# Squares on three engines, and q's angles as two 32-row products side by side

## The diff under test

The squares of eight units go to VectorE, of four to GpSimd, of four to ScalarE, which squares a unit right behind the sines of the next one. The rows of `stk` are laid out by head first (32 rows for each of the four heads), so that q's angles of one head use 32 rows; the two heads of a unit are two products with different rows and different banks. The subtraction of turns for q's units is cut into four products of 32 columns, except for unit 15. `parts` is written twice, once for each part of the projection, and read in one transfer. The copy of kv into its padded form comes right behind the rounding of unit 12; the router's ranks and its base move by one step. The projection's high and low parts are selected by a mask, in more steps of setup.

```diff
-POOL_SQ = (1, 3, 4, 6, 8, 10, 12)
+POOL_SQ = (1, 3, 8, 12)
+ACT_SQ = (7, 9, 11, 14)
+DVE_SQ = tuple(u for u in range(UNITS) if u not in POOL_SQ + ACT_SQ)
...
             def write(b, side):
-                dst = parts_dram[b, side].rearrange("i r n -> r i n")
-                sp.dma_start(dst, parts[:, side, :, :].bitcast(F32)).then_inc(s["parts_out"], 16)
-                hold(sp, "parts_out", 32, b, 16 * side + 16)
+                for j in range(PARTS):
+                    for i in range(PARTS):
+                        sp.dma_start(parts_dram[b, side, :, j, i], parts[:, side, i, :].bitcast(F32))\
+                            .then_inc(s["parts_out"], 16)
+                hold(sp, "parts_out", 32 * SPL, b, 16 * SPL * (side + 1))
             def read(b, side, hg):
-                rows = parts_dram[b, side].rearrange("i (d h) n -> (i d) (h n)", d=DH)
-                src = rows[:, hg * G * LEN:(hg + 1) * G * LEN].rearrange("r (g n) -> r g n", g=G)
-                half = PARTS * DH * G
-                for j in range(PARTS):
-                    sp.dma_start(stk[j * half:(j + 1) * half, side, hg, :].bitcast(F32), src).then_inc(stk_in[side][hg], 16)
+                rows = parts_dram[b, side].rearrange("(a g) j i d n -> a (g j i d) n", a=HG)
+                sp.dma_start(stk[:, side, hg, :].bitcast(F32), rows[hg]).then_inc(stk_in[side][hg], 16)
...
             def angles(b, ph, u):
                 else:
                     for t in range(2):
-                        mm = pe.matmul(a[:, t * 512:(t + 1) * 512], proj_stk[:, 2 * half + t, :],
-                                       stk[:, 1, hg, :], start=True, stop=False, skip_group_check=True)
+                        g = 2 * half + t
+                        rows = slice(g * PADH, (g + 1) * PADH)
+                        mm = pe.matmul(a[:, t * 512:(t + 1) * 512], proj_stk[rows, g, :], stk[rows, 1, hg, :],
+                                       start=True, stop=False, skip_group_check=True)
...
             def reduce_turns(b, ph, u):
+                tiles = [slice(32 * i, 32 * i + 32) for i in range(G)] if HALF <= u < UNITS - 1 else [slice(0, P)]
                 for t in range(2):
-                    mm = pe.matmul(ang[:, slot(ph, u), t * 512:(t + 1) * 512], negi[:, :],
-                                   turns[:, u % 2, t * 512:(t + 1) * 512], start=False, stop=True,
-                                   skip_group_check=True)
+                    for cols in tiles:
+                        mm = pe.matmul(ang[cols, slot(ph, u), t * 512:(t + 1) * 512], negi[:, cols],
+                                       turns[:, u % 2, t * 512:(t + 1) * 512], start=False, stop=True,
+                                       skip_group_check=True)
...
+            def square(b, u):
+                if u % UNITS not in ACT_SQ:
+                    return
+                wait(act, "sines", UNITS, b, u + 1)
+                f = feats[:, u % HALF, 1, :]
+                act.activation(f, f, ACT.Square).then_inc(s["sq_a"], 1)
...
                     sines(b, ph, u)
+                    if not (first and u == 0):
+                        square(b, u - 1)
...
-            BEFORE_ROUND = ((6, moments), (10, take_logits), (13, move_base))
-            AFTER_ROUND = ((5, residual), (10, largest))
-            AFTER_SQUARE = ((5, statistics), (10, which), (12, take_ranks), (13, slot_numbers))
+            BEFORE_ROUND = ((6, moments), (10, take_logits))
+            AFTER_ROUND = ((5, residual), (10, largest), (12, take_ranks), (12, move_base))
+            AFTER_SQUARE = ((5, statistics), (10, which), (13, slot_numbers))
...
                     if u == 11:
                         kvT_evac(b)
+                    if u == 12:
+                        kv_evac(b)
...
-                    if u == 12:
-                        kv_evac(b)
```

More of the change, by code:

```diff
@@ L51 @@
 N_WLOADS = 12
-N_SETUP = 4
+N_SETUP = 5
 BO_STEPS = 10
-POOL_SQ = (1, 3, 4, 6, 8, 10, 12)
+POOL_SQ = (1, 3, 8, 12)
+ACT_SQ = (7, 9, 11, 14)
 TURN = 1.0 / (2.0 * math.pi * math.sqrt(DH))
@@ L90, in slot, with before @@
     return (UNITS * phase + u) % RING
-def before(u, pool):
-    return sum((x in POOL_SQ) == pool for x in range(u))
+DVE_SQ = tuple(u for u in range(UNITS) if u not in POOL_SQ + ACT_SQ)
+def before(u, whose):
+    return sum(x in whose for x in range(u))
 def build(nc, x, proj, Wq, bq, Wk, bk, Wv, bv, Wo, bo, W1, b1, W2, b2, Wr, br,
           c_ident, c_negi, c_mask, c_iota, c_base, c_tile, c_tri, c_tok, c_pad, out):
-    parts_dram = nc.dram_tensor("parts_dram", [BATCH, 2, PARTS, P, LEN], F32).ap()
+    parts_dram = nc.dram_tensor("parts_dram", [BATCH, 2, HEADS, PARTS, PARTS, DH, LEN], F32).ap()
     routed_dram = nc.dram_tensor("routed_dram", [(EXP + 1) * REGION, XW], F32).ap()
@@ L117, in build @@
         mask = sb("mask", [P, G])
+        is_part = sb("is_part", [P, PARTS])
         w_raw = sb("w_raw", [P, 4, P])
@@ L123, in build @@
         bqk = sb("bqk", [2, P])
-        bqk_p = sb("bqk_p", [2, P])
         bqk_t = sb("bqk_t", [P, 2])
@@ L129, in build @@
         pr = sb("pr", [STK, FEAT])
-        pr_part = sb("pr_part", [STK, FEAT], F32R)
+        pr_high = sb("pr_high", [STK, FEAT], F32R)
+        pr_part = sb("pr_part", [STK, FEAT])
         proj_stk = sb("proj_stk", [STK, G, FEAT], F32R)
@@ L249, in build @@
             "raw_T", "raw_ev", "pad_ok", "setup", "sel_0", "sel_ok", "sel_mm", "sel_ev",
-            "angles", "rounded", "reduced", "sines", "sq_v", "sq_p",
+            "angles", "rounded", "reduced", "sines", "sq_v", "sq_p", "sq_a",
             "xT_mm", "xT_ev", "q_mm", "q_ev", "k_mm", "k_ev", "v_mm", "v_ev", "split", "parts_out",
@@ L371, in _ @@
             sp.dma_start(w_raw[:, 1, :], Wq).then_inc(s["qv_in"], 16)
-            for q in range(SPL):
-                sp.dma_start(pr[q * DH * G:(q + 1) * DH * G, :], proj.unsqueeze(1).broadcast_to([DH, G, FEAT]))\
-                    .then_inc(s["proj_in"], 16)
+            sp.dma_start(pr[:, :], proj.unsqueeze(0).broadcast_to([G * SPL, DH, FEAT])).then_inc(s["proj_in"], 16)
             sp.dma_start(w_raw[:, 2, :], Wv).then_inc(s["qv_in"], 16)
@@ L510, in _ @@
             pe.transpose(raw_bank[0][:, 0:P], w_raw[:, 0, :], ident[:, :])
-            pe.wait_ge(s["pad_ok"], 1)
-            pe.transpose(raw_bank[0][:, P:P + 2], bqk_p[:, :], ident[0:2, 0:2]).then_inc(s["raw_T"], 1)
+            pe.wait_ge(s["bias_in"], 32)
+            pe.transpose(raw_bank[0][:, P:P + 2], bqk[:, :], ident[0:2, 0:2]).then_inc(s["raw_T"], 1)
             def x_T(b, *free):
@@ L544, in wo_turn @@
             def wo_turn():
-                pe.wait_ge(s["pad_ok"], 2)
+                pe.wait_ge(s["pad_ok"], 1)
                 pe.wait_ge(s["xT_ev"], 2)
@@ L569, in angles @@
                 elif u == 0:
-                    wait(pe, stk_in[0][0], 16 * PARTS, b, 0)
+                    wait(pe, stk_in[0][0], 16, b, 0)
                 elif half == 0:
-                    wait(pe, stk_in[side][hg], 16 * PARTS, b, 16 * PARTS)
+                    wait(pe, stk_in[side][hg], 16, b, 16)
                 wait(pe, "sines", UNITS, b, u - RING + 1)
@@ L590, in reduce_turns @@
                 wait(pe, "rounded", UNITS, b, u + 1)
+                tiles = [slice(32 * i, 32 * i + 32) for i in range(G)] if HALF <= u < UNITS - 1 else [slice(0, P)]
                 for t in range(2):
-                    mm = pe.matmul(ang[:, slot(ph, u), t * 512:(t + 1) * 512], negi[:, :],
-                                   turns[:, u % 2, t * 512:(t + 1) * 512], start=False, stop=True,
-                                   skip_group_check=True)
+                    for cols in tiles:
+                        mm = pe.matmul(ang[cols, slot(ph, u), t * 512:(t + 1) * 512], negi[:, cols],
+                                       turns[:, u % 2, t * 512:(t + 1) * 512], start=False, stop=True,
+                                       skip_group_check=True)
                 mm.then_inc(s["reduced"], 1)
             def squared(b, u):
-                wait(pe, "sq_v", UNITS - len(POOL_SQ), b, before(u + 1, False))
-                wait(pe, "sq_p", len(POOL_SQ), b, before(u + 1, True))
+                wait(pe, "sq_v", len(DVE_SQ), b, before(u + 1, DVE_SQ))
+                wait(pe, "sq_p", len(POOL_SQ), b, before(u + 1, POOL_SQ))
+                wait(pe, "sq_a", len(ACT_SQ), b, before(u + 1, ACT_SQ))
             def kv_product(b, u, *free):
@@ L865, in proj_evac @@
                 wait(act, "split", 2, b, side - 1)
-                wait(act, "parts_out", 32, b, 16 * side - 16)
+                wait(act, "parts_out", 32 * SPL, b, 16 * SPL * (side - 1))
                 act.activation(parts[:, side, 0, :], misc[:, bank, :], ACT.Identity,
@@ L940, in body @@
                     sines(b, ph, u)
+                    if not (first and u == 0):
+                        square(b, u - 1)
             sequences(body)
+            square(BATCH, -1)
             act.activation(warm[:, :], zero_t[:, :], ACT.Sigmoid)
```

(31 more changed lines are left out.)

## The program it belongs to

```python
def _fourier_kernel(x, proj_mat):                       # x: b, 512, 16 heads, 8
    p = jnp.einsum('blhd,dm->blhm', x, proj_mat) / math.sqrt(D_HEAD)
    return jnp.concatenate([jnp.cos(p), jnp.sin(p)], axis=-1) / math.sqrt(D_KMAP)
q = (x @ Wq.T + bq).reshape(Bv, Lv, N_HEAD, D_HEAD)
k = (x @ Wk.T + bk).reshape(Bv, Lv, N_HEAD, D_HEAD)
v = (x @ Wv.T + bv).reshape(Bv, Lv, N_HEAD, D_HEAD)
q_prime = _fourier_kernel(q, proj_mat)
k_prime = _fourier_kernel(k, proj_mat)
kv = jnp.einsum('blhm,blhd->bhmd', k_prime, v)
out = jnp.einsum('blhm,bhmd->blhd', q_prime, kv)
...
x = _layernorm(x + out @ Wo.T + bo)        # then the experts and a second layer norm
```

## Where the time went without the edit

| | before |
|---|---|
| median of 3 runs | 525.64 us (525.46 to 525.82) |
| profiled execution: time, span | 526.61 us, 524.8 us |
| TensorE busy | 475.4 us, 91% |
| VectorE busy | 414.2 us, 79% |
| ScalarE busy | 370.9 us, 71% |
| GpSimd busy | 393.5 us, 75% |
| products with the turns, L592, 256 | 77.8 us |
| angles of k, L579, 128 | 48.5 us |
| angles of q, L584, 128 | 49.1 us |
| sum over k's features, L612, 1024 | 69.1 us |
| product of q's features, L643, 512 | 66.1 us |
| squares on VectorE, L1085, 72 | 92.8 us, 1289 ns each |
| squares on GpSimd, L1464, 56 | 106.8 us, 1908 ns each |

### Its profile

How to read it: one execution, slowest core, us unless ns; L and a number is a source line. 1 busy time by engine, 2 the same in 40 slices (tenths; PEclk the granted TensorE clock), 3 DMA queues, 4 the chain that set the end, 5 groups by cost and what they waited for, 6 DMA issues and landing times.

```text
span 524.8 us, 12192 instructions
## 1 busy us (share of the span) xinstructions
PE 475.4 (91%) x3739; PEld 277.5 (53%) x3739; DVE 414.2 (79%) x920; ACT 370.9 (71%) x505; POOL 393.5 (75%) x463
## 2 busy tenths in 40 slices
PE   5799999999999999999999998888999999999713
PEld 3343343343344344344344343338999989999701
DVE  4868979979979978988988887567678977777554
ACT  3797888797887888788788787585555555555235
POOL 2383398798888889889779779985777788687654
PEclk9999999999999999999999999899999999999957
DMA  4563154153154154143234221032222333222194
GB/s 102 174 201 122 27 156 126 56 161 122 45 157 162 37 146 153 39 137 137 67 116 141 62 62 47 1 82 58 63 64 73 89 108 94 65 80 59 36 326 156
DMA packets 44740, 53.94 MB, mean 103 GB/s; under 512 B 8563, under 2 KB 25237, under 8 KB 44677
## 3 DMA queue, kind: packets, MB, share of 16 engines
q1 hardware_dynamic: 39728, 43.82, 28.2%
q0 software_dynamic: 4320, 8.95, 5.1%
q10 hardware_dynamic: 628, 0.38, 0.3%
HBM read 33.09 MB, written 20.04 MB: 101 GB/s over the span
## 4 chain that ended last, share of the span: by engine, by line
PE 64%; POOL 13%; issue 6%; DVE 6%; DMA 3%; SPq 3%; ACT 2%; DVEq 0%; POOLq 0%; ACTq 0%
PE misc L643 11%; PE ang L795 10%; PE ang L804 10%; PE ang L592 8%; PE misc L612 7%; POOL rows_s L1489 5%; PE ang L579 5%; PE ang L584 5%; POOL feats L1464 3%; DVE turns L1077 2%; PE misc L531 1%; POOL rstd L1482 1%; ACT feats L883 1%; DMA feats<-expert_dram 1%; PE misc L658 1%
## 5 line engine op out<-in xcount | busy, mean ns | idle before, releaser
L1077 DVE TENSOR_SCALAR turns<-ang 128x1024 f16<-128x1024 f32 x128 | 156.1, 1220 | 44.2 <-PE ang L584 27.1
L882 ACT ACTIVATE feats<-ang 128x1024 f32<-128x1024 f32 x128 | 131.2, 1025 | 62.3 <-PE ang L592 61.6
L1464 POOL TENSOR_TENSOR feats<-feats 128x1024 f32<-128x1024 f32 x56 | 106.8, 1908 | 58.2 <-ACT feats L883 57.7
L883 ACT ACTIVATE feats<-ang 128x1024 f32<-128x1024 f32 x128 | 131.2, 1025 | 0.0
L1085 DVE TENSOR_TENSOR feats<-feats 128x1024 f32<-128x1024 f32 x72 | 92.8, 1289 | 0.6 <-ACT feats L883 0.6
L1633 POOL DMA_INDIRECT routed_dram<-rows_s,slots x64 | 76.2, 1190 | 18.9 <-issue 18.3
L1663 POOL DMA_INDIRECT expert_dram<-feats x71 | 69.9, 985 | 24.5 <-DVE feats L1388 15.5
L592 PE MATMUL ang<-turns,negi 128*128 128x512 f16 x256 | 77.8, 386 | 10.5 <-DVE turns L1077 10.4
L795 PE MATMUL ang<-feats 128*128 128x128 f32 x568 | 76.1, 277 | 3.9 <-DVE feats L1340 3.0
L953 ACT ACTIVATE feats<-experts 128x644 f32 x71 | 52.5, 739 | 34.2 <-DVE feats L1388 27.0
L804 PE MATMUL ang<-experts,feats 128*128 x568 | 75.6, 276 | 0.4 <-DVE feats L1348 0.4
(11 more groups left out here) (199 smaller groups left out, 551.6 us busy)
## 6 DMA issues: line engine op xcount, KB each, us to landing
stk<-parts_dram SPq DMA_DIRECT2D x126, 128.0 KB, 2.7
parts_dram<-parts SPq DMA_DIRECT2D x16, 512.0 KB, 3.2
feats<-routed_dram SPq DMA_DIRECT2D x72, 65.5 KB
experts<-ffn_W SPq DMA_DIRECT2D x16, 256.0 KB, 3.2
feats<-expert_dram SPq DMA_DIRECT2D x16, 256.0 KB, 5.3
out<-feats SPq DMA_DIRECT2D x8, 256.0 KB, 2.1
x_all<-attn_x SPq DMA_DIRECT2D x7, 256.0 KB, 5.1
expert_dram<-feats POOLq DMA_INDIRECT x71
```

The source lines that it names most:

```text
L882: act.activation(f[:, 0, :], a, ACT.Sin, scale=TWO_PI)
L883: act.activation(f[:, 1, :], a, ACT.Sin, scale=TWO_PI / 2).then_inc(s["sines"], 1)
L1077: dve.tensor_scalar(turns[:, u % 2, :], ang[:, slot(ph, u), :], MAGIC, -MAGIC, ALU.add, ALU.add)\
L1464: pool.tensor_tensor(f, f, f, ALU.mult).then_inc(s["sq_p"], 1)
```

## On the chip

The kernel now needs 3.7% less time.

The changed kernel takes 507.21 us (median of 4 runs, 505.87 to 508.88), the kernel before 525.73 us beside it. The ratio is 0.963, with a 95% interval of 0.958 to 0.968: 18.5 us less, where 7.6 us less had been forecast and 510.5 was the lower end of the range.

What follows compares the result with a forecast made beforehand. The prediction took TensorE as the limit while the eight sequences stream through attention (busy 38.90 of 40 us). From 525.6 us it took 13.5 for q's angles, added 5 for ScalarE waits and 1 for the start: 518 us, between 510.5 and 525.

Steps and rivals of the forecast that it cites:

- room, but off the path: GpSimd loses three squares of 1.9 us and VectorE one of 1.3; neither was expected to change the time.
- The eviction of kv moves by at most one square in a unit that had none on VectorE: nothing.: VectorE's copy of kv into padded form: its move by at most one square was to cost nothing.
- 5 us in all, to be lost to waits: ScalarE's four new squares in q's half, about 0.92 us each: 0.6 us per batch lost to waits.
- The angles: q's two angle products on TensorE run side by side: 0.21 us less per unit, 1.7 per batch, 13.5 in all.
- The start: Start of the kernel: four writes in place of one and a longer projection setup may delay it by 1 us.

## Looking back

### Why the forecast had the direction and missed the size

The prediction was 518 us, between 510.5 and 525. It credited 13.5 us to q's angles, took 5 us off for waits on ScalarE's new squares and 1 us for the start, and held the other moves to be worth nothing. The main cause of the outcome is in what it held to be worth nothing: what stands in VectorE's and GpSimd's queues ahead of an operation that TensorE needs. The new squares and the new order, put into the kernel before without any of the new angle products, took 511.36 us (ratio 0.971); the whole change took 507.21 us (ratio 0.963). Counted in the profiles up to the last batch's copy of `kvT`, ahead of the experts, squares and order gave 12.4 us and the angles with their layout and cut 7.3 us.

- **The step that failed: "room, but off the path", of the squares taken from VectorE and GpSimd.** TensorE was busy 38.90 of 40 us, and I read that as a limit and spent nothing on the missing 1.1 us. I counted one square less for VectorE and three less for GpSimd, and not where they stand: VectorE gives four squares away (units 7, 9, 11, 14) and takes three over (4, 6, 10). By the list of waits it is one wait of about 0.9 us for VectorE's turns and one of 0.3 us for GpSimd's normalized rows per batch, at fixed places. The chain of the kernel before, at unit 12 (start us, us, what):

```profile
246.04 0.28 DVE kvT L1097
246.33 0.12 DVE feats L1085
246.45 0.83 issue
247.37 1.23 DVE turns L1077
248.65 0.60 PE ang L592 x2
```

  and the whole of the square in VectorE's timeline, of which the chain shows two pieces:

```profile
246.24 1.22 DVE L1085 TENSOR_TENSOR feats<-feats 128x1024 f32<-128x1024 f32 x1
```

  The copy of `kvT` waits for the last product of k; the square of unit 9 follows it, and only then come the turns that TensorE waits for. With that one square given to ScalarE, and nothing else changed, a batch fell from 41.05 to 40.10 us and the kernel took 517.3 us (526.3 beside it). All sixteen squares in their new places and the new order brought it to 39.74 us; there the wait of 0.3 us for GpSimd's rows, still present with unit 9's square moved alone, is gone too. Which of the other squares does that wasn't tested. An engine with 5 us to spare per batch (VectorE, 34.69 of 40 us busy) was on the path at one unit of sixteen.

- **"The eviction of kv moves by at most one square in a unit that had none on VectorE: nothing."** It had none only under the old split. With the new one unit 10's square is VectorE's, and it stands ahead of the eviction. The squares in the old order brought a batch only to 40.75 us; with the new order it took 39.74 us. Taken back out of the changed kernel, the order costs 0.96 us per batch (39.56 against 38.60 us; 515.34 us in all). With the old squares the same order did nothing (526.61 us, ratio 0.999). Squares and order are one change in two parts: the first moves a wait, the second removes it.

- **The last batch was not in the sum at all.** There GpSimd also builds the tables of the experts, and TensorE's products of k wait for its squares behind them. With seven squares on GpSimd the last batch took 46.96 us (kernel before), 45.87, 46.22, 46.82 and 48.09 us in the four kernels that kept them; with four squares it took 40.57 us (changed kernel) and 40.58 to 42.99 us in the eight others. That is 4 us of the 18.5, once. The chain of the kernel before shows it:

```profile
324.38 1.49 POOL qk_f L1545
...
325.94 0.88 POOL qk_f L1546
326.89 1.90 POOL feats L1464
328.93 1.90 PE misc L612 x16
```

- **"5 us in all, to be lost to waits" on ScalarE: they cost nothing that shows.** A square holds ScalarE for 0.95 us from its start to the next sine's, about the 0.92 forecast. The four raised its busy time from 34.2 to 37.1 us per batch, less than four times that: instructions back to back overlap by some 0.1 us, and ScalarE now stands idle less often between them. Between 60 and 260 us of the changed kernel the list of waits has no wait of TensorE's products for ScalarE, and TensorE is busy 38.56 of 38.60 us of a batch. Exchanging one of the squares against one outside the half of q left a batch at 38.66 us. ScalarE is busy 96% of a batch (37.08 of 38.59 us), and the chain of waits of a steady batch does not pass through it.

- **The angles: the mechanism was right, the sum of it too large, because one unit's saving was counted eight times.** A pair of products took 0.43 us side by side and 0.66 us when both were put on the same 64 rows, which cost the kernel 9 us (516.64 against 507.21 us) and a batch 1.56 us. A plain unit went from 2.11 to 1.84 us, 0.27 us against the 0.21 forecast. But a whole batch fell only from 39.74 us (squares and order alone) to 38.60 us, 1.1 us and not 1.7. The chains of the two kernels stay on TensorE through the half of q, and show where the rest is (us from one pair of angle products to the next, in order):

| q's eight intervals | 1 | 2 | 3 | 4 | 5 | 6 | 7 | 8 | sum |
|---|---|---|---|---|---|---|---|---|---|
| squares and order alone | 2.50 | 3.13 | 2.01 | 2.12 | 1.51 | 3.12 | 2.10 | 3.20 | 19.69 |
| changed kernel | 2.62 | 3.04 | 1.84 | 1.84 | 1.52 | 2.93 | 1.84 | 2.92 | 18.55 |
| less | -0.12 | 0.09 | 0.17 | 0.28 | -0.01 | 0.19 | 0.26 | 0.28 | 1.14 |

  Only three intervals give the whole 0.27 us. In the first the subtraction belongs to k's last unit and is not cut, which leaves a third change of shape. The first and the second start right behind 128x128 work, where the old pair took only 0.46 us, and the third and the sixth behind products with 8 columns, where it took 0.57 us. In the fifth, transposes of `kvT` follow the cut subtraction and take 0.37 in place of 0.22 us. With no cut at all a batch took 39.25 us; the cut without the 32-row angles left the kernel at 526.15 us (ratio 1.000) and a batch at 40.85 in place of 41.05 us.

  The page "TensorEngine Tiling (Array Packing)" of the Trainium skill says, under Key Properties, that different tiles can run in parallel and that a change of tiling mode drains the engine. The traces here agree with the first (0.43 against 0.66 us), and with a cost of a change (1.84 us for a unit with one change fewer, against 1.96); a drain itself isn't seen in them.

- **The start** was forecast to lose 1 us and loses 1.4 us (42.18 against 40.82 us to the first `kvT` copy).

What sets the changed kernel's batch is TensorE's order of work, on which the chain stays through a whole batch. About 0.1 us beneath it lies the layer norm of the batch before: with TensorE's subtraction cut in the other units too a batch took 38.57 us, and the chain then led through VectorE's square, the statistics and GpSimd's 4.4 us of normalization.

### What to carry to other kernels

When an engine is busy 97% of a stretch, look up what the other 3% wait for before pricing anything on the other engines: a releaser with much idle time can still hold one fixed place of the loop, and one operation moved from ahead of it is worth the wait that it causes, each time around the loop (here 0.95 us, for a square of 1.22 us). Cut the span by an operation that comes once per iteration, and treat the last iteration, where other work joins, as a stretch of its own. Judge a reordering together with the reassignment it was made for; each alone can look worthless. And when a saving is counted per unit, look at what stands ahead of and behind each unit: here three of eight gave the full amount.

### What the runs showed of the hardware

- Two products of 32 rows with different rows and different banks run side by side: 0.43 us for two of 512 columns, 0.66 us on shared rows. The gain is visible in the start-to-start distance and in the busy time, not in the length of one product: its mean by its own record rose from 465 to 494 ns.
- What a change of tile shape cost TensorE depended on the shapes: 0.12 us for a third change in a unit of q (1.96 against 1.84 us), and about 0.2 us ahead of the old angle pair (0.66 us behind products with 32 columns, 0.47 us behind 128x128 transposes). So eight products of 32 columns in the shape of their neighbour beat two of 128 columns here.
- A square of 128x1024 took 1091 ns by its own record on ScalarE and held it for 0.95 us up to the next instruction's start; on VectorE its mean was 1376 ns, on GpSimd 2002 ns.
- k's angles were not split by rows: in the kernel all four heads of one of their products write into one bank. Whether a split would run there wasn't tried.
